# Arguments and factor contracted over all 128 rows, carried products first in their unit, Gelu called once early, last output stored in halves

## The chip, the cores and the metric

One core of a Trainium2 chip runs the whole program. The metric is the device time of one execution in microseconds (us), from start to end. A profiled execution also gives a span, from the first to the last instruction. TensorE does the matrix products (its weight loads are recorded apart), VectorE, ScalarE and GpSimd the elementwise work, and SyncE issues most transfers.

## The reference, cut to what matters

Eight sequences of 256 tokens and 256 channels go through one cross-attention layer with exponential gates (an mLSTM form) and one soft mixture of 16 experts.

```python
# attention: 8 heads of 32 channels; q is the normalised x, k = v = ctx
csum   = cumsum(log_sigmoid(ftilde))
Dtilde = tril(csum[:, None] - csum[None, :]) + itilde
D      = exp(Dtilde - max_d)
Ctilde = (q @ k.T) * D / TAU
H      = (Ctilde @ v) / (max(abs(sum(Ctilde)), exp(-max_d)) + 1e-6)
x      = x + groupnorm(H) * gn_w + gn_b
# mixture of experts: 16 experts of 16 slots
xn       = layernorm(layernorm(x)) * ln_gamma + ln_beta
logits   = unit(xn) @ unit(mu)
dispatch = softmax(logits, tokens);  combine = softmax(logits, experts and slots)
slot_out = gelu(dispatch.T @ xn @ w1 + b1) @ w2 + b2
x        = x + combine @ slot_out
```

## The kernel before, in words

Every engine has its own instruction list, written out by hand, and the lists meet only through semaphores (`wait_ge`, `then_inc`). A sequence b is cut into two chunks c of 128 tokens; v = 2b + c numbers the 16 chunks. There are four stages.

1. **Front**: X and ctx are loaded, normalised and transposed, and the gates are turned into rows. The transfers `MROW<-MHL` and `GROW<-GHL` put these rows where TensorE can use them, three pieces a number (bf16) so that their sum is exact enough.
2. **Attention** (the loop over v on TensorE). `scores(v)` is 8 products with 32 rows each (L777). `args(v, half)` builds the exponent for four heads in one bank: one product adds the causal mask (L739, 128 rows), one adds the row terms from MROW and GROW (L741, 64 rows: even sequences use partitions 0 to 63, odd ones 64 to 127). ScalarE takes the exponential (`decay`, L548), VectorE multiplies it into the scores (`cmul`, L1181). `pv(b, c)` is 8 products into 32 output columns each (L824); in the second chunk it also holds the two carried products (L817), which add what the first chunk hands on and stand between the two groups of four. `state` (L792, 128 rows) and `factor` (L801, 32 rows of REP and ROWS) make what is carried, `kv` and `qf` on VectorE (L1164, L1171) finish it, and `recon` (L841, L844) turns the heads back to tokens. `post_a`, `head_rs` (GpSimd, L458), `post_b`, `lstats` and `lnorm` normalise.
3. **Routing** (the loop over k). For each sequence the steps are spread over several k: transposes (L857, L879, L891, L901), logits (L867), the two softmaxes, slot inputs (L913). On VectorE a k holds, in this order, `edc`, `dnorm`, `ecT`, `colmax`, `rowmax`, and in the first k's also what is left of `post`, `lnorm` and `lstats` for the last sequences.
4. **Experts**: the products with W1 (L979), Gelu on ScalarE (L673), the products with W2 (L994), the combination (L1006), the last sum on VectorE (L1357) and the store (L337).

HSZ holds the Gelu results and must be zero elsewhere; ScalarE zeroes it as its first work (L506). MROW's constant rows and REP are made by ScalarE after the fourth copy of the front (L513, L515).

## Time and profile before

| | |
|---|---|
| median of 3 runs | 200.58 us (200.44 to 200.74) |
| the profiled execution | 201.24 us, span 199.5 us |
| TensorE busy | 176.7 us, 89% of the span |
| VectorE, ScalarE, GpSimd busy | 143.3, 101.6 and 82.6 us |

The profiled execution is 1.74 us longer than its span. In the rows, "32\*128" after MATMUL means 32 rows by 128 columns of TensorE's array in use; "idle before" in brackets is what the engine waited for. The stages lie at about 0 to 48 us (front), 48 to 113 us (attention), 113 to 167 us (routing) and 167 to 199.5 us (experts).

### The profile page before, as it was taken

How to read it: one execution, taken by the hardware profiler on the slowest of the kernel's cores; microseconds unless marked ns; L12 is line 12 of the kernel's file. 1: busy time of each engine (PE TensorE's matmuls, PEld its weight loads, DVE VectorE, ACT ScalarE, POOL GpSimd, SP SyncE). 2: the span in 40 equal slices, each digit the busy share in tenths (PEclk: the TensorE clock that was granted, in tenths of full speed). 3: DMA queues.
4: the chain of work that ended last, by engine and by line, in shares of the span. 5: the costliest groups of instructions: out<-in, count | busy, mean ns of one | idle time of the engine just before them, and what ended most of it. 6: DMA issues, size and time to landing. Idle time of an engine off the chain costs nothing.

```text
span 199.5 us, 4127 instructions
## 1 busy us (share of the span) xinstructions
PE 176.7 (89%) x1479; PEld 125.7 (63%) x1479; DVE 143.3 (72%) x378; ACT 101.6 (51%) x242; POOL 82.6 (41%) x115
## 2 busy tenths in 40 slices
PE   0539999997999999999999999399999988799992
PEld 0436566673557666666666788278999857466571
DVE  3489999996567568898989789998666840346543
ACT  6129459523956553555656658668976733500000
POOL 5176696944040548486966799611100000000000
PEclk9999999999999999999999999969999999999999
DMA  4996399100001000000000000000000000011333
GB/s 125 274 359 199 66 227 166 22 6 7 6 8 28 29 9 5 4 4 2 6 3 0 0 2 5 0 0 0 3 0 0 2 0 3 3 53 62 100 105 105
DMA packets 14181, 9.96 MB, mean 50 GB/s; under 512 B 5560, under 2 KB 14144, under 8 KB 14160
## 3 DMA queue, kind: packets, MB, share of 16 engines
q1 hardware_dynamic: 14128, 9.68, 19.1%
q8 instruction: 12, 0.20, 0.4%
q14 instruction: 9, 0.07, 0.1%
q10 hardware_dynamic: 32, 0.01, 0.0%
HBM read 7.39 MB, written 2.10 MB: 48 GB/s over the span
## 4 chain that ended last, share of the span: by engine, by line
PE 57%; DVE 27%; SPq 4%; DMA 4%; issue 3%; ACT 2%; POOL 1%; ACTq 0%; DVEq 0%
PE PS L1006 8%; PE PS L913 5%; PE PS L741 4%; PE PS L777 4%; PE PS L824 4%; PE PS L739 4%; PE PS L841 4%; PE PS L994 4%; PE PS L867 3%; DVE Q L1058 3%; DMA X<-in_x 3%; DVE VM L1035 3%; PE PS L817 2%; PE PS L792 2%; PE PS L844 2%
## 5 line engine op out<-in xcount | busy, mean ns | idle before, releaser
L458 POOL TENSOR_TENSOR SM<-SM,neghalf 128x16 f32<-128x16 f32 x8 | 23.5, 2936 | 5.1 <-DVE SM L1203 5.1
L415 POOL TENSOR_TENSOR X<-X,GNB 128x512 f32<-128x512 f32 x8 | 10.2, 1278 | 28.0 <-PE PS L777 28.0
L867 PE MATMUL PS<-MU,QKT 128*128 128x256 f32 x64 | 16.9, 412 | 0.6 <-ACT QKT L592 0.6
L548 ACT ACTIVATE D<-PS 128x512 f32<-128x512 f32 x16 | 9.6, 597 | 13.9 <-PE PS L741 9.9
L504 ACT COPY QKT<-PS 128x512 f32<-128x512 f32 x16 | 8.8, 586 | 14.9 <-PE PS L691 14.9
L701 PE MATMUL PS<-QKT,WZ 128*64 128x256 f32 x64 | 15.7, 391 | 0.0
L1006 PE MATMUL PS<-QKT,VE 128*128 128x256 f32 x64 | 15.7, 390 | 0.0
L867 PEld LDWEIGHTS PS<-MU,QKT 128*128 128x128 f32 x64 | 12.9, 207 | 2.9 <-issue 1.0
L548 ACT ACTIVATE C<-PS 128x512 f32<-128x512 f32 x16 | 9.6, 598 | 9.6 <-PE PS L741 9.4
L1006 PEld LDWEIGHTS PS<-QKT,VE 128*128 128x128 f32 x64 | 11.6, 189 | 4.2 <-issue 2.5
L1357 DVE SCALAR_TENSOR_TENSOR QKT<-PS,RCI,Q 128x256 f32<-128x256 f32 x16 | 7.0, 480 | 9.3 <-PE PS L1006 9.3
L1181 DVE TENSOR_TENSOR C<-PS,C 128x1024 f32<-128x1024 f32 x8 | 9.8, 1222 | 5.1 <-PE PS L777 5.1
L347 POOL TENSOR_TENSOR VE<-C,VM 128x248 f32<-128x248 f32 x16 | 10.8, 695 | 5.0 <-DVE VM L1045 5.0
L739 PE MATMUL PS<-late,identb 128*128 128x512 bf16 x30 | 11.5, 382 | 1.6 <-ACT C L548 0.7
L777 PE MATMUL PS<-QKT 32*128 32x128 f32 x256 | 12.2, 293 | 0.0
L701 PEld LDWEIGHTS PS<-QKT,WZ 128*64 128x64 f32 x64 | 8.4, 140 | 5.8 <-issue 2.0
L1181 DVE TENSOR_TENSOR D<-PS,D 128x1024 f32<-128x1024 f32 x8 | 9.8, 1222 | 2.9 <-PE PS L777 2.4
L689 PE MATMUL PS<-ident,Q 128*128 128x128 f32 x32 | 7.6, 324 | 4.8 <-DVE Q L1058 4.6
L741 PE MATMUL PS<-MROW,GROW 64*128 64x512 bf16 x30 | 11.6, 387 | 0.0
L841 PE MATMUL PS<-RP,HTS 128*128 128x132 f32 x64 | 11.4, 301 | 0.1
L913 PE MATMUL PS<-QKT 128*128 128x256 f32 x48 | 11.4, 379 | 0.0
L777 PEld LDWEIGHTS PS<-QKT 32*128 32x128 f32 x256 | 9.2, 184 | 3.2 <-issue 3.1
(182 smaller groups left out, 441.3 us busy)
## 6 DMA issues: line engine op xcount, KB each, us to landing
X<-in_x SPq DMA_DIRECT2D x8, 256.0 KB, 5.1
C<-in_ctx SPq DMA_DIRECT2D x16, 128.0 KB, 4.0
W<-in_L_ffn_w SPq DMA_DIRECT2D x4, 512.0 KB, 9.2
out<-QKT SPq DMA_DIRECT2D x8, 256.0 KB, 2.1
MROW<-MHL SPq DMA_DIRECT2D x24, 4.0 KB
MU<-in_L_ffn_mu SPq DMA_DIRECT2D x1, 256.0 KB, 5.1
B2R<-in_L_ffn_b SPq DMA_DIRECT2D x16, 16.0 KB, 1.7
GROW<-GHL SPq DMA_DIRECT2D x14, 6.0 KB
```

The costliest lines, as they stand in the source:

```text
L347: pool.tensor_tensor(VE[:, NC * b + c, :, 0:HD - 1], CX[c][:, b].rearrange("p (h v) -> p h v", h=H)[:, :, 0:HD - 1], VM[:, NC * b + c].uns ...
L458: pool.tensor_tensor(SM[:, u, 4], SM[:, u, 3], neghalf[:], ALU.pow).then_inc(gn_rs, 1)
L548: act.activation(DEC[b % 2][:, c, half:H:2, :], PS[:, arg_bank(v, half), :].rearrange("p (h i) -> p h i", h=HPC), ACT.Exp).then_inc(dec_sb, 1)
L701: mm = pe.matmul(PS[0:2 * GH, 2 + g, 0:SEQ], WZ[:, k, w:w + 2 * GH], QKT[:, NC * b:NC * b + NC, k, :], start=(b % GB == 0 and k == 0), sto ...
L739: pe.matmul(PS[:, bank, :].rearrange("p (j i) -> p j i", j=HPC), identb[:], late[:].unsqueeze(1).to_broadcast([P, HPC, P]), start=True, st ...
L741: pe.matmul(PS[:, bank, :].rearrange("p (j i) -> p j i", j=HPC), GROW[r0:r0 + KA, half, c * P:(c + 1) * P], MROW[r0:r0 + KA, HPC * half:HP ...
L777: mm = pe.matmul(PS[:, r, hh * P:(hh + 1) * P], QKT[rows, v, DC + hh, :], QKT[rows, v, hh, :], start=True, stop=True)
L841: pe.matmul(PS[:, bank, hh * HW:(hh + 1) * HW], HTS[:, b % 2, c, hh, :], RP[:, hh].rearrange("p r x -> p (r x)"), start=True, stop=True)
L867: mm = pe.matmul(PS[:, 1, c * ES:(c + 1) * ES], XNT[:, b % 2, k, c * P:(c + 1) * P], MU[:, k], start=(k == 0), stop=(k == DC - 1))
L913: mm = pe.matmul(PS[:, 5, k * ES:(k + 1) * ES], xnb(b)[:, c, k * P:(k + 1) * P], ED[:, b % 2, c], start=(c == 0), stop=(c == NC - 1))
L1006: mm = pe.matmul(PS[:, 4 + b % 2, c * D:(c + 1) * D], ECT[:, b, k, c * P:(c + 1) * P], SO[:, b % 2, k], start=(k == 0), stop=(k == EC - 1))
L1181: dve.tensor_tensor(d, PS[:, 0:HPC, 0:DC * P], d, ALU.mult).then_inc(c_sb, 1)
```

## The change

It makes seven edits.

- MROW and GROW get a second buffer instead of sharing 128 partitions between even and odd sequences, and the product of L741 runs over all 128 rows; the rows without data meet zeros in MROW.
- REP and ROWS get 128 rows (VectorE zeroes ROWS first), and the product of `factor` runs over all 128.
- The two carried products move to the head of `pv(b, 1)`, ahead of all eight products into 32 columns.
- HSZ, HTS and SQT share one buffer HOME. It is zeroed by GpSimd at the end of its list, no longer by ScalarE at the start. ScalarE makes REP and both copies of MROW's constant rows first of all.
- Gelu is called once on one column when k is 11, ahead of the last slot copies.
- The last sequence's store is cut into its two chunks.
- `lstats` of the last sequence moves on VectorE from k = 3 to the end of k = 4, its `lnorm` from 4 to 5, its `sqn` on ScalarE from 5 to 6.

```diff
-        HSZ = sb("HSZ", [P, NB, EP, 2 * S])
+        HOME = sb("HOME", [P, NB * EP * 2 * S])
+        HSZ = HOME[:].rearrange("p (b e m) -> p b e m", b=NB, e=EP)
+        HTS = HOME[:, 0:4 * NC * P].rearrange("p (u c k i) -> p u c k i", u=2, c=NC, k=2)
+        SQT = HOME[:, 4 * NC * P:8 * NC * P].rearrange("p (u c k i) -> p u c k i", u=2, c=NC, k=2)
...
-        MROW = sb("MROW", [P, H, SEQ], BF16)
-        GROW = sb("GROW", [P, 2, SEQ], BF16)
+        MROW = sb("MROW", [P, 2, H, SEQ], BF16)
+        GROW = sb("GROW", [P, 2, 2, SEQ], BF16)
-        IND = sb("IND", [P, 2, HPC])
-        INDS = sb("INDS", [P, HPC])
-        REP = sb("REP", [GH, GH, HD])
+        IND = sb("IND", [P, HPC])
+        REP = sb("REP", [P, GH, HD])
...
-        ROWS = sb("ROWS", [GH, 2, 4, P])
+        ROWS = sb("ROWS", [P, 2, 4, P])
...
-            sp.wait_ge(rows_ind, 1)
+            sp.wait_ge(rows_ind, 2)
...
-                r0 = RB * (b % 2)
                 for a in range(NS):
-                    sp.dma_start(MROW[r0 + a:r0 + a + 1], MHL[hb, b // GB, a, :]).then_inc(rows_in[b % 2], 16)
+                    sp.dma_start(MROW[a:a + 1, b % 2], MHL[hb, b // GB, a, :]).then_inc(rows_in[b % 2], 16)
                 for k in range(2 if b else 0):
                     hk = slice(H * (b % GB) + HPC * k, H * (b % GB) + HPC * k + HPC)
-                    sp.dma_start(GROW[r0 + NS:r0 + KR, k, :], GHL[hk, b // GB]).then_inc(rows_in[b % 2], 16)
+                    sp.dma_start(GROW[NS:KR, b % 2, k, :], GHL[hk, b // GB]).then_inc(rows_in[b % 2], 16)
...
             for b in range(NB):
-                sp.wait_ge(y_sb, NC * (b + 1))
-                sp.dma_start(out[b].rearrange("(c p) d -> p c d", p=P), Y[:, b % 2]).then_inc(y_out[b % 2], 16)
+                if b < NB - 1:
+                    sp.wait_ge(y_sb, NC * (b + 1))
+                    sp.dma_start(out[b].rearrange("(c p) d -> p c d", p=P), Y[:, b % 2]).then_inc(y_out[b % 2], 16)
+                else:
+                    for c in range(NC):
+                        sp.wait_ge(y_sb, NC * b + c + 1)
+                        sp.dma_start(out[b, c * P:(c + 1) * P], Y[:, b % 2, c]).then_inc(y_out[b % 2], 16)
             sp.wait_ge(y_out[0], 16 * (NB // 2))
-            sp.wait_ge(y_out[1], 16 * (NB // 2))
+            sp.wait_ge(y_out[1], 16 * (NB // 2 - 1 + NC))
...
-                                   pattern=[[-RB, 2], [-NS, HPC]], channel_multiplier=1).then_inc(ind_step, 1)
+                                   pattern=[[-NS, HPC]], channel_multiplier=1).then_inc(ind_step, 1)
                 pool.wait_ge(ind_step, 2)
                 pool.affine_select(out=IND[:], in_=IND[:], compare_op=ALU.is_gt, fill=0.0, base=2 * NS,
-                                   pattern=[[RB, 2], [NS, HPC]], channel_multiplier=-1).then_inc(ind_step, 1)
-                pool.wait_ge(ind_step, 3)
-                pool.tensor_tensor(INDS[:], IND[:, 0], IND[:, 1], ALU.add).then_inc(ind_step, 1)
+                                   pattern=[[NS, HPC]], channel_multiplier=-1).then_inc(ind_step, 1)
...
+            pool.wait_ge(rec_ps, NT)
+            pool.memset(HOME[:], 0.0).then_inc(hs_zero, 1)
...
-            act.activation(HSZ[:].rearrange("p b e m -> p (b e m)"), ident[:, 0:1].to_broadcast([P, NB * EP * 2 * S]),
-                           ACT.Copy, scale=0.0).then_inc(hs_zero, 1)
+            act.copy(REP[:], ident[:, 0:GH].unsqueeze(2).to_broadcast([P, GH, HD])).then_inc(rep_sb, 1)
+            act.wait_ge(ind_step, 3)
+            for u in range(2):
+                act.copy(MROW[:, u].rearrange("p (k j) n -> p k j n", k=2),
+                         IND[:].unsqueeze(1).unsqueeze(3).to_broadcast([P, 2, HPC, SEQ])).then_inc(rows_ind, 1)
             qk_copy(0)
...
-            act.wait_ge(ind_step, 4)
-            act.copy(MROW[:].rearrange("p (k j) n -> p k j n", k=2),
-                     INDS[:].unsqueeze(1).unsqueeze(3).to_broadcast([P, 2, HPC, SEQ])).then_inc(rows_ind, 1)
-            act.copy(REP[:], ident[0:GH, 0:GH].unsqueeze(2).to_broadcast([GH, GH, HD])).then_inc(rep_sb, 1)
...
+                if g == 0:
+                    act.wait_ge(rows_zero, 1)
+                act.activation(ROWS[0:GH, g, 2, :], G[0:GH, g, 0:P], ACT.Exp, bias=NM[0:GH, g, P - 1:P]).then_inc(tok_rows, 1)
+                act.activation(ROWS[0:GH, g, 3, :], NM[0:GH, g, P:SEQ], ACT.Exp, bias=M[:, g, P - 1:P]).then_inc(tok_rows, 1)
+                act.activation(ROWS[0:GH, g, 0:2, :], CM[:].rearrange("r (c i) -> r c i", c=NC), ACT.Exp,
                                scale=-1.0).then_inc(tok_rows, 1)
...
-                act.dma_start(GROW[NS:KR, k, :], GHL[HPC * k:HPC * k + HPC, 0]).then_inc(rows_in[0], 16)
+                act.dma_start(GROW[NS:KR, 0, k, :], GHL[HPC * k:HPC * k + HPC, 0]).then_inc(rows_in[0], 16)
...
-                if k == 5:
+                if k == 6:
                     sqn(NB - 1)
+                if k == NB + 3:
+                    act.activation(JNK[:, 0:1], ident[:, 0:1], ACT.Gelu)
...
-                k, r0 = 2 * v + half, RB * (b % 2)
+                k = 2 * v + half
...
-                pe.matmul(PS[:, bank, :].rearrange("p (j i) -> p j i", j=HPC), GROW[r0:r0 + KA, half, c * P:(c + 1) * P],
-                          MROW[r0:r0 + KA, HPC * half:HPC * half + HPC, c * P:(c + 1) * P],
+                pe.matmul(PS[:, bank, :].rearrange("p (j i) -> p j i", j=HPC), GROW[:, b % 2, half, c * P:(c + 1) * P],
+                          MROW[:, b % 2, HPC * half:HPC * half + HPC, c * P:(c + 1) * P],
                           start=False, stop=True).then_inc(arg_ps, 1)
...
                 if c == 1:
                     pe.wait_ge(kv_sb, b + 1)
                     pe.wait_ge(qf_sb, b + 1)
-
-                def carried(hh):
-                    return pe.matmul(PS[:, 6, (2 + hh) * P:(3 + hh) * P], KVS[:, b % 2, hh, :], QF[:, b % 2, hh, :],
-                                     start=(hh == 1), stop=(hh == 0))
+                    for hh in range(2):
+                        mm = pe.matmul(PS[:, 6, (2 + hh) * P:(3 + hh) * P], KVS[:, b % 2, hh, :], QF[:, b % 2, hh, :],
+                                       start=False, stop=False)
+                    mm.then_inc(ho_ps, 1)
                 for hh in range(2):
-                    if hh == 1 and c == 1:
-                        carried(0)
-                        carried(1).then_inc(ho_ps, 1)
                     for r in range(HPC):
                         mm = pe.matmul(PS[HD * r:HD * r + HD, 6, (2 * c + hh) * P:(2 * c + hh + 1) * P],
                                        VE[:, NC * b + c, HPC * hh + r, :], DEC[b % 2][:, c, 2 * r + hh, :],
-                                       start=(c == 0 or hh == 0), stop=(c == 0 or hh == 1))
+                                       start=(c == 0 and hh == 0), stop=(c == 1 and hh == 1))
                 mm.then_inc(hd_ps, 1)
...
-                    tr = pe.transpose(PS[:, bank, c0 + i * GH:c0 + (i + 1) * GH], ROWS[:, g, i, :], ident[0:GH, 0:GH])
+                    tr = pe.transpose(PS[:, bank, c0 + i * GH:c0 + (i + 1) * GH], ROWS[0:GH, g, i, :], ident[0:GH, 0:GH])
...
+            dve.memset(ROWS[:], 0.0).then_inc(rows_zero, 1)
...
                 if k == 3:
                     lnorm(NB - 2)
+                if k == 4:
                     lstats(NB - 1)
-                if k == 4:
+                if k == 5:
                     lnorm(NB - 1)
```

**TensorE, end of one sequence's second chunk, before.** L739 and L741 are the two products of `args`, L824 those of `pv` (written as four rows of eight where nothing stands between), L817 the carried ones, L841 and L844 `recon`, L792 `state`, L801 `factor`, L777 `scores`. From the second `args` of a chunk on:

```order
L739 MATMUL PS<-late,identb 128x512
L741 MATMUL PS<-MROW,GROW 128x512
L792 MATMUL PS<-VE,EK 128x128 x2
L801 MATMUL PS<-ROWS,REP 128x128 x2
L777 MATMUL PS<-QKT 128x128 x8
L739 MATMUL PS<-late,identb 128x512
L741 MATMUL PS<-MROW,GROW 128x512
L824 MATMUL PS<-D,VE 32x128 x4
L817 MATMUL PS<-QF,KVS 128x128 x2
L824 MATMUL PS<-D,VE 32x128 x4
L841 MATMUL PS<-RP,HTS 128x132 x2
L844 MATMUL PS<-RS,SQT 128x4 x2
```

**The same place after.** Here L745 and L747 are `args`, L822 the carried products, L827 `pv`, L798 `state`, L807 `factor`, L783 `scores`.

```order
L745 MATMUL PS<-late,identb 128x512
L747 MATMUL PS<-MROW,GROW 128x512
L798 MATMUL PS<-VE,EK 128x128 x2
L807 MATMUL PS<-ROWS,REP 128x128 x2
L783 MATMUL PS<-QKT 128x128 x8
L745 MATMUL PS<-late,identb 128x512
L747 MATMUL PS<-MROW,GROW 128x512
L822 MATMUL PS<-QF,KVS 128x128 x2
L827 MATMUL PS<-D,VE 32x128 x8
L844 MATMUL PS<-RP,HOME 128x132 x2
L847 MATMUL PS<-RS,HOME 128x4 x2
```

The carried products now follow `args` directly and the eight of `pv` stand together; the order is otherwise the same. The rows show the output's shape, not the rows of the array: L747 and L807 now use 128 of them, L741 used 64 and L801 used 32.

**VectorE, in k = 3 and k = 4 of routing, before.** L1247 is `lnorm` of the seventh sequence, which ends k = 3, L1224 to L1240 `lstats` of the eighth; with L1275 (`edc`) k = 4 begins.

```order
L1247 SCALAR_TENSOR_TENSOR XNQ<-XNQ,SS,BET 128x256 x2
L1224 BN_STATS ST<-Q 128x6 x2
L1227 BN_AGGR MV<-ST 128x2 x2
L1230 TENSOR_SCALAR SS<-MV 128x2
L1240 SCALAR_TENSOR_TENSOR XNQ<-Q,MV,GAM 128x256 x2
L1275 COPY QKT<-PS 128x512
L1261 RECIPROCAL DR<-DS 128x2
L1264 TENSOR_SCALAR QKT<-QKT,DR 128x256 x2
L1269 COPY VE<-PS 128x512
L1256 TENSOR_REDUCE DM<-PS 128x2
```

**The same place after.** L1251 is the same `lnorm`, L1279 to L1256 the steps of k = 4 from `edc` to `rowmax`, L1228 to L1244 `lstats` of the eighth sequence.

```order
L1251 SCALAR_TENSOR_TENSOR XNQ<-XNQ,SS,BET 128x256 x2
L1279 COPY QKT<-PS 128x512
L1265 RECIPROCAL DR<-DS 128x2
L1268 TENSOR_SCALAR QKT<-QKT,DR 128x256 x2
L1273 COPY VE<-PS 128x512
L1260 TENSOR_REDUCE DM<-PS 128x2
L1256 TENSOR_REDUCE SS<-QKT 128x2
L1228 BN_STATS ST<-Q 128x6 x2
L1231 BN_AGGR MV<-ST 128x2 x2
L1234 TENSOR_SCALAR SS<-MV 128x2
L1244 SCALAR_TENSOR_TENSOR XNQ<-Q,MV,GAM 128x256 x2
```

The four instructions of `lstats` now stand behind the five steps of k = 4 instead of ahead of them.

## Rows read from the trace of the kernel before

**Rows 1.** The chain that ended last, in order of time: start, length, piece.

```profile
47.83 0.39 PE PS L739
...
84.47 0.57 PE PS L824 x16
...
109.56 0.70 PE PS L777 x16
```

**Rows 2.** Two stretches: length, busy us (instructions) of PE, PEld, DVE, ACT, POOL; PEclk, DMA.

```profile
83.65:92.50 8.85, 8.73 (x101) 5.77 (x100) 7.70 (x19) 5.04 (x12) 7.05 (x6) 1.00 0.01 3
130.30:133.70 3.40, 3.40 (x10) 2.62 (x9) 3.37 (x12) 2.08 (x9) 0.86 (x1) 0.50 0.00 0
```

**Rows 3.** TensorE in one attention period: start us, us, engine, line, operation.

```profile
82.61 0.39 PE L741 MATMUL PS<-MROW,GROW 64*128 64x512 bf16 x1
...
83.78 0.38 PE L739 MATMUL PS<-late,identb 128*128 128x512 bf16 x1
...
85.89 0.38 PE L739 MATMUL PS<-late,identb 128*128 128x512 bf16 x1
86.20 0.39 PE L741 MATMUL PS<-MROW,GROW 64*128 64x512 bf16 x1
86.52 0.71 PE L792 MATMUL PS<-VE,EK 128*128 128x128 f32 x4
87.16 0.59 PE L801 MATMUL PS<-ROWS,REP 32*128 32x128 f32 x3
87.49 0.39 PE L777 MATMUL PS<-QKT 32*128 32x128 f32 x3
...
88.24 0.39 PE L739 MATMUL PS<-late,identb 128*128 128x512 bf16 x1
88.57 0.39 PE L741 MATMUL PS<-MROW,GROW 64*128 64x512 bf16 x1
88.88 0.42 PE L824 MATMUL PS<-D,VE 128*32 128x128 f32 x8
89.24 0.71 PE L817 MATMUL PS<-QF,KVS 128*128 128x128 f32 x4
```

**Rows 4.** TensorE timeline: two neighbours that both use 128 rows.

```profile
38.49 0.39 PE L751 MATMUL PS<-late,identb 128*128 128x512 bf16 x1
...
38.72 1.02 PE L753 MATMUL PS<-ident,G 128*128 128x512 f32 x2
```

**Rows 5.** VectorE timeline in the same period.

```profile
88.30 0.41 DVE L1171 TENSOR_TENSOR QF<-QKT,PS 128x256 f32<-128x256 f32 x1
```

**Rows 6.** ScalarE timeline: the first exponential behind the second `softplus`.

```profile
54.14 0.60 ACT L548 ACTIVATE C<-PS 128x512 f32<-128x512 f32 x1
```

**Rows 7.** Timelines of VectorE and TensorE where routing fills up.

```profile
131.17 0.74 DVE L1224 BATCH_NORM_STATS2 ST<-Q 128x6 f32<-128x256 f32 x2
...
133.04 0.68 DVE L1275 COPY QKT<-PS 128x512 f32<-128x512 f32 x1
...
136.15 0.87 DVE L1247 SCALAR_TENSOR_TENSOR XNQ<-XNQ,SS,BET 128x256 f32<-128x256 f32 x2
...
128.74 0.66 PE L901 MATMUL PS<-ident,QKT 128*128 128x128 f32 x4 [2.40 <-DVE QKT L1264]
...
133.74 0.60 PE L879 MATMUL PS<-ident,QKT 128*128 128x128 f32 x4
134.50 0.66 PE L901 MATMUL PS<-ident,QKT 128*128 128x128 f32 x4 [0.16 <-DVE QKT L1264]
...
139.99 0.60 PE L901 MATMUL PS<-ident,QKT 128*128 128x128 f32 x4
```

**Rows 8.** ScalarE timeline: the first Gelu of the experts.

```profile
170.17 1.28 ACT L673 ACTIVATE HSZ<-QKT 64x512 f32<-64x512 f32 x2 [1.53 <-DVE QKT L1338]
```

**Rows 9.** The end: VectorE's last sums, and the time the stores take to land.

```profile
196.01 0.88 DVE L1357 SCALAR_TENSOR_TENSOR QKT<-PS,RCI,Q 128x256 f32<-128x256 f32 x2 [0.85 <-PE PS L1006]
...
DMA to landing us min/median/max: 2.1/2.1/2.8
```

More of the change, by code:

```diff
@@ L46, in xattn_ffn @@
     EPC = P // S
-    RB = P // 2
     NS = 3
     KR = NS + NS * HPC
-    KA = RB
     HW = HPC * (HD + 1)
@@ L142, in xattn_ffn @@
         QF = sb("QF", [P, 2, DC, P])
-        HTS = sb("HTS", [P, 2, NC, 2, P])
-        SQT = sb("SQT", [P, 2, NC, 2, P])
         HB = sb("HB", [P, 2, NC, 2 * HW + H])
@@ L205, in xattn_ffn @@
         hs_zero = sem("hs_zero")
+        rows_zero = sem("rows_zero")
         hpb_sb = sem("hpb_sb")
@@ L528, in token_rows @@
                 act.wait_ge(row_step, 8 * g + 8)
-                act.activation(ROWS[:, g, 2, :], G[0:GH, g, 0:P], ACT.Exp, bias=NM[0:GH, g, P - 1:P]).then_inc(tok_rows, 1)
-                act.activation(ROWS[:, g, 3, :], NM[0:GH, g, P:SEQ], ACT.Exp, bias=M[:, g, P - 1:P]).then_inc(tok_rows, 1)
-                act.activation(ROWS[:, g, 0:2, :], CM[:].rearrange("r (c i) -> r c i", c=NC), ACT.Exp,
+                if g == 0:
[3 more added lines that the diff above has]
+                act.activation(ROWS[0:GH, g, 0:2, :], CM[:].rearrange("r (c i) -> r c i", c=NC), ACT.Exp,
                                scale=-1.0).then_inc(tok_rows, 1)
```

## Prediction

> **What bounds the kernel now.** I read the chain that ended last first. From 47.83 us, where the rows of the second sequence have landed, to the scores of the last chunk at 109.56 us, almost every piece of it is TensorE work [rows 1]. So attention is paced by TensorE. The busy times by stretch confirm it and show how far behind the next engine is: in one period of two chunks, 8.85 us long, TensorE is busy 8.73 us and VectorE 7.70 [rows 2]. TensorE's own rows in such a period then show what it spends the time on, and the timelines of ScalarE and VectorE what releases it. Behind attention comes a stretch in which routing fills up and VectorE leads; its end is taken up below. From there to the end TensorE leads again, and the tail is the last store.
>
> **What a change of array form costs.** The reader should look at distances between starts. L739 and L741 stream the same 512 bf16 columns, L739 over 128 rows and L741 over 64, and both take 0.38 to 0.39 us each: the rows used do not set the time. But L741 starts 0.31 us behind L739 (85.89 to 86.20) or 0.33 (88.24 to 88.57) [rows 3], while L753, which uses 128 rows as its forerunner L751 does, starts 0.23 us behind it for the same 512 columns [rows 4]. So a step from 128 rows to 64 costs about 0.09 us, and so does the step back: L792 starts 0.32 behind L741 [rows 3]. The Trainium skill says, on the page TensorEngine Tiling (Array Packing), section Key Properties, that a change of tiling mode drains the engine. By that rule each switch taken out pays, as these rows show.
>
> **Attention, one period** (two chunks, 8.85 us). The change takes out:
> - four steps L739 to L741: (0.31 + 0.33) x 2 less 4 x 0.23 = 0.36 us;
> - the step L741 to `state`: 0.32 less 0.23 = 0.09 us;
> - around the carried products. Before: L741 to `pv` 0.31 (88.57 to 88.88), four products 0.36 (88.88 to 89.24), the carried ones 0.64 (as the four of `state`, 86.52 to 87.16), four products 0.36: 1.67 us [rows 3]. After: 0.23 to the carried ones, 0.64 for them, and the undivided `pv` 0.57 [rows 1]: 1.44. That is 0.23 us.
> - `factor` brings nothing. Before, `state`, `factor` and `scores` take 0.64 + 1.08 = 1.72 us (86.52 to 88.24). The rows show why `factor` is cheap: the scores' first three instructions start at 87.49, when the last of `factor` has not ended, since they use other rows of the array [rows 3]. After, `state` no longer ends in a switch and its four take 0.11 each (three of L801 take 0.33, 87.16 to 87.49), `factor` takes 0.64 with its switch to the scores, and the scores alone 0.65 to 0.70 [rows 1]: 1.73 to 1.78. I take -0.03.
>
> The sum is 0.36 + 0.09 + 0.23 - 0.03 = 0.65 us a period.
>
> **Does another engine take it back?** ScalarE: L739 at 83.78 needs the exponential of what L741 made at 82.61 [rows 3]. This distance of 1.17 us stays, but it starts 0.09 us sooner like the rest, so nothing is lost. VectorE: a new period would be 8.20 us, its work is 7.70 [rows 2], so 0.5 us of idle time is left. The tight place is QF: it ends at 88.71 (88.30 + 0.41) [rows 5], 0.17 us ahead of `pv(b, 1)` at 88.88 [rows 3]. This wait stood at the head of the unit before too. `factor` now ends 1.0 us after the start of `state` instead of 1.3, but VectorE comes to `kv` straight from other work, so `qf` would end, by the same distances, about 4.7 us behind the odd scores, when TensorE too is at the carried products. It is close to a dead heat; I take 0.02 us off, 0.63 a period. From the first odd scores to the last there are six periods of this kind (56.5 to 109.5): 3.8 us.
>
> Ahead of them, TensorE is held at 47.83 by a transfer that nothing here hastens [rows 1], and then by ScalarE, whose exponential at 54.14 stands behind a `softplus` with two table loads [rows 6]. What ScalarE passes on is what its first two arguments gain, 0.2 us; the switches behind it give 0.2 more. So 0.4 us, and attention together 4.2. Bounds: 2.4, if VectorE gives half of each period back, and 4.7, if the first stretch gave its switches in full.
>
> **Filling of routing.** `lstats` of the last sequence, 131.17 to 133.04, is 1.87 us ahead of `edc`, `dnorm` and then TensorE's L901 at 134.50, which waits for it. If that were all, 1.87 us would go. But TensorE was not free much sooner: its L879 starts at 133.74 and takes 0.44 [rows 7] (four starts of 0.11, as L801's), so it would have been ready at 134.2. It was late because its clock was granted at 0.50, the lower of its two levels, from 130.3 to 133.7 [rows 2], behind an idle 2.40 us that ended at 128.74 [rows 7]. The idle time stays. So the gain lies between 0.3 us (the fall comes in the same place) and 1.87 (it does not come); the slow 3.4 us cost 1.7, and if part of them falls into the idle time, less. No row fixes the place, and I take the middle, 1.0 us. `lstats` goes behind k = 4, where TensorE needs 5.5 us from one L901 to the next (134.50 to 139.99, 5.3 without its waits) and VectorE 3.1 for the five steps (133.04 to 136.15) and 1.87 for `lstats`, 5.0 together [rows 7]: just covered. If the cover failed, the loss would be what sticks out, a few tenths.
>
> **The rest.** The last store: VectorE's two sums start at 196.01 and take 0.88, so the store can be issued at 196.9, and it lands 2.1 us on [rows 9]. In halves, the first is issued 0.44 us sooner and the second carries half the bytes. Below, the gain is nothing (the fixed part of 2.1 is all), above it is 0.44; most of a transfer of 256 KB is streaming, so I take 0.35. The early Gelu: the first real one waits 1.53 us for VectorE [rows 8], which hid the table load; nothing gained, and nothing lost as the call fits in ScalarE's wait for the last slot product. The front: ScalarE's long copies move into the time before the first transpose, VectorE's memset into its wait for X, and what leads there is VectorE and the transfers: nothing. If the ScalarE block lasted longer than that wait, the front would slip by the difference. GpSimd's zeroing of HOME comes when its list is empty, over 20 us before Gelu.
>
> **Sum.** 4.2 + 1.0 + 0.35 = 5.55 us. The profiled execution is 201.24 us (span 199.5 and 1.74 around it), which makes 195.7; it is 0.66 above the median of the runs, 200.58, against which the forecast is given: 195.0 us.
>
> **The rivals.**
> - *VectorE becomes the pace* (0.13). For it: 7.70 of 8.20 us and the dead heat at QF. Against: 0.5 us of idle time a period. It keeps 0.3 us a period: 0.4 + 1.8 + 1.0 + 0.35 = 3.55, 197.0 us.
> - *The overlap of `factor` and scores is worth more than the sum has it* (0.07). By the rows above, 0.2 us is lost in each of seven places, and if `state` keeps its 0.64, nothing comes back: 1.4 us less, 196.4 us. The Trainium skill says on TensorE: Matmul & The Clock Gate, Part 3, that products with few rows take as long as full ones and gain by running at once on different rows; this rule speaks against widening `factor`.
> - *The switches are not what costs* (0.09): the change does not do what it says, and L741 stays 0.31 behind L739 for another reason, its own weights. For it: only one kind of pair shows 0.23 [rows 4]. Then routing and the store remain: 1.35 us, 199.2 us.
> - *The clock does not fall at all* (0.12): 0.87 us more, 194.1 us.
> - *Slower* (0.04): the clock falls in the stretches where TensorE leads, for instance in routing behind 134.5 us. Each us at 0.50 costs 0.5 us; it decides from 11 us at that level. Against it: the one fall in the trace is 3.4 us long and follows idle time, and those stretches have almost none.
>
> **How the numbers follow.** The likeliest case, 195.0 us, gets 0.55. The range takes in the case without a fall and the ones at 196.4 and 197.0, with a few tenths of margin: 193.6 to 197.6. Left out are the ineffective switches and the slow case. A measurement of this kernel can tell about 0.2%, 0.4 us, from no change. Faster by more than that 0.93, within it 0.03, slower 0.04.
>
> **What would show it.** The 128-row successor of L741 0.23 us behind its forerunner, not 0.31; a period of 8.2 us; `pv(b, 1)` without a waiting time for QF; `scores` directly behind `factor` without overlapping it; the chunk at L901 (k = 5) starting 1 us sooner relative to the last scores; the granted clock in that stretch; the last landing 0.35 us sooner behind VectorE's last sum. I am wrong if VectorE appears in the chain within attention, or if the distances do not shrink.

## Result and the profile after

| | before | changed |
|---|---|---|
| median, same chip | 200.66 us (200.44 to 201.27, 4 runs) | 193.49 us (192.79 to 194.86, 4 runs) |
| the profiled execution | 201.24 us, span 199.5 | 194.86 us, span 193.1 |
| TensorE busy | 176.7 us | 169.5 us |
| one period of attention | 8.85 us | 7.92 us |

The ratio is 0.9646, 95% interval 0.9588 to 0.9705: 7.2 us faster by the medians, where 5.55 us were forecast. 195.0 us was predicted, with a range from 193.6 to 197.6; the measured median lies 0.11 us below the range. A second measurement of the same program on another chip, told below, gave 194.34 us and a ratio of 0.9672. On other chips some executions ran slower, at a lower granted clock and over 1.5% above the fastest of their kernel; the ratios leave them out.

The changed kernel spreads more than the one before on this chip: its four executions took 192.79, 193.22, 193.75 and 194.86 us, with mean granted clocks of 1.00, 1.00, 0.989 and 0.982. The profiled one is the slowest of them.

**One period of attention, after.** The timeline of TensorE, from the arguments ahead of `state` to the next odd scores (those of a sequence's second chunk); L745 and L747 are the lines that were L739 and L741, L798 is `state`, L807 `factor`, L783 the scores, L822 the carried products, L827 `pv`. One f32 product shows as two rows of work, so the two products of `state` are "x4"; "a group of four" below means such a pair.

```profile
81.89 0.38 PE L745 MATMUL PS<-late,identb 128*128 128x512 bf16 x1
82.11 0.38 PE L747 MATMUL PS<-MROW,GROW 128*128 128x512 bf16 x1
82.32 0.61 PE L798 MATMUL PS<-VE,EK 128*128 128x128 f32 x4
82.76 0.61 PE L807 MATMUL PS<-ROWS,REP 128*128 128x128 f32 x4
...
83.96 0.39 PE L745 MATMUL PS<-late,identb 128*128 128x512 bf16 x1
84.19 0.38 PE L747 MATMUL PS<-MROW,GROW 128*128 128x512 bf16 x1
84.40 0.61 PE L822 MATMUL PS<-QF,KVS 128*128 128x128 f32 x4
84.94 0.64 PE L827 MATMUL PS<-D,VE 128*32 128x128 f32 x16
85.52 0.72 PE L844 MATMUL PS<-RP,HOME 128*128 128x132 f32 x4
...
86.65 0.38 PE L747 MATMUL PS<-MROW,GROW 128*128 128x512 bf16 x1
86.95 0.73 PE L783 MATMUL PS<-QKT 32*128 32x128 f32 x16
```

Read starts against starts, beside [rows 3]. L747 uses 128 rows now, still takes 0.38 us, and starts 0.22 or 0.23 us behind L745, where it was 0.31 to 0.33. What follows L747 on 128 rows starts 0.21 us behind it (82.11 to 82.32); the odd scores, which use 32 rows, still start 0.30 us behind (86.65 to 86.95). The distances fall into two kinds by whether the form of the array changes; the experiments test that this is the reason.

**How full the engines are in it.** One period, odd scores to odd scores, and a stretch of routing; columns as in [rows 2].

```profile
79.03:86.95 7.92, 7.80 (x101) 5.75 (x100) 7.63 (x20) 5.04 (x13) 6.20 (x5) 1.00 0.01 3
121.40:128.10 6.70, 5.73 (x20) 5.10 (x21) 5.34 (x14) 2.47 (x9) 0.76 (x1) 0.50 0.00 0
```

VectorE has 7.63 us of work in a period of 7.92. It kept 1.15 us of slack before [rows 2] and keeps 0.29 now. The second row is the other thing to see: the granted clock is 0.50, 1.2 GHz, for the whole of a stretch in which routing fills up. Before, the fall was 3.4 us long [rows 2]; here it is about twice that.

**Where VectorE and TensorE meet.** VectorE's timeline in the same period.

```profile
83.95 0.41 DVE L1175 TENSOR_TENSOR QF<-QKT,PS 128x256 f32<-128x256 f32 x1
```

QF ends at 84.36, the carried products start at 84.40, 0.21 us behind L747 as everything else on 128 rows does: a dead heat, and TensorE shows no wait.

**Filling of routing, after.** TensorE's timeline; L904 is the line that was L901.

```profile
122.37 1.11 PE L904 MATMUL PS<-ident,QKT 128*128 128x128 f32 x4 [2.40 <-DVE QKT L1268]
...
124.99 3.47 PE L870 MATMUL PS<-MU,QKT 128*128 128x256 f32 x8
...
128.73 0.60 PE L904 MATMUL PS<-ident,QKT 128*128 128x128 f32 x4
```

The idle 2.40 us is the one of [rows 7], but the clock has fallen already at its end: the four of L904 take 1.11 us, where they took 0.66. TensorE reaches k = 5 without a wait, and VectorE, in its own timeline, waits for it instead:

```profile
128.93 0.69 DVE L1260 TENSOR_REDUCE DM<-PS 128x2 f32<-128x512 f32 x1 [2.11 <-PE PS L882]
```

**The first Gelu and the end.** ScalarE's timeline, then VectorE's, then the page's row of the last stores (KB each, us to landing).

```profile
158.50 1.28 ACT L671 ACT_TABLE_LOAD   x1
...
164.11 1.28 ACT L679 ACTIVATE HOME<-QKT 64x512 f32<-64x512 f32 x2 [2.83 <-DVE QKT L1343]
```

```profile
189.95 0.87 DVE L1362 SCALAR_TENSOR_TENSOR QKT<-PS,RCI,Q 128x256 f32<-128x256 f32 x2 [0.85 <-PE PS L1009]
```

```profile
out<-QKT SPq DMA_DIRECT2D x2, 128.0 KB, 1.8
```

The first Gelu waits 2.83 us for VectorE, 1.30 more than in [rows 8]: the table load has only become waiting time. From the start of the last sums to the end of the span 3.49 us passed before (196.01 to 199.5, [rows 9]), 3.15 now (189.95 to 193.1). A half lands 1.8 us behind its issue.

**The sum again.** Where the spans of the two profiled executions differ, cut at the same marks:

| stretch | before | after | gain | forecast |
|---|---|---|---|---|
| to the first L745 (before: L739) behind the landed rows | 47.83 | 46.99 | 0.84 | 0 |
| from there to the odd scores behind it | 8.71 | 8.15 | 0.56 | 0.4 |
| from there to the last scores, 12 chunks | 52.95 | 47.67 | 5.28 | 3.8 |
| last scores to L904 (before: L901) at k = 5 | 25.01 | 25.92 | -0.91 | 1.0 |
| from there to the end | 65.0 | 64.37 | 0.63 | 0.35 |
| sum | | | 6.40 | 5.55 |

No stretch hits. Attention gives 1.6 us more than forecast (5.84, not 4.2), routing 1.9 less in this execution, and the front moved though it was forecast not to. The experiments take attention first, then routing, the front and the end.

### The profile page after: what moved, and what is told of

It is laid out like the page before. It is cut to its first block, busy times and chain, and to the rows that moved or that the text cites. A ratio compares the mean times of both kernels' runs of the same rounds, so it can differ in the third digit from the quotient of the medians.

```text
span 193.1 us, 4131 instructions
## 1 busy us (share of the span) xinstructions
PE 169.5 (88%) x1479; PEld 126.4 (65%) x1479; DVE 145.5 (75%) x379; ACT 101.4 (53%) x243; POOL 84.7 (44%) x115
## 4 chain that ended last, share of the span: by engine, by line
PE 54%; DVE 25%; ACT 6%; SPq 5%; issue 3%; DMA 3%; POOL 2%; ACTq 0%; DVEq 0%
PE PS L1009 8%; PE PS L916 6%; PE PS L870 5%; PE PS L783 4%; PE PS L745 4%; PE PS L997 4%; PE PS L844 4%; DVE Q L1061 3%; PE PS L827 3%; PE PS L747 3%; DVE VM L1038 3%; DMA X<-in_x 2%; DVE ST L1053 2%; SPq L325 2%; PE PS L982 2%
## 5 line engine op out<-in xcount | busy, mean ns | idle before, releaser
L745 PE MATMUL PS<-late,identb 128*128 128x512 bf16 x30 | 11.4, 382 | 3.7 <-ACT C L552 1.6
L783 PEld LDWEIGHTS PS<-QKT 32*128 32x128 f32 x256 | 8.6, 185 | 5.3 <-issue 4.5
L783 PE MATMUL PS<-QKT 32*128 32x128 f32 x256 | 11.6, 296 | 0.0
L844 PE MATMUL PS<-RP,HOME 128*128 128x132 f32 x64 | 11.4, 301 | 0.2 <-ACT HB L569 0.2
L747 PE MATMUL PS<-MROW,GROW 128*128 128x512 bf16 x30 | 11.3, 378 | 0.0
```

The lines of the kernel that those rows point to most:

```text
L745: pe.matmul(PS[:, bank, :].rearrange("p (j i) -> p j i", j=HPC), identb[:], late[:].unsqueeze(1).to_broadcast([P, HPC, P]), start=True, st ...
L747: pe.matmul(PS[:, bank, :].rearrange("p (j i) -> p j i", j=HPC), GROW[:, b % 2, half, c * P:(c + 1) * P], MROW[:, b % 2, HPC * half:HPC * ...
L783: mm = pe.matmul(PS[:, r, hh * P:(hh + 1) * P], QKT[rows, v, DC + hh, :], QKT[rows, v, hh, :], start=True, stop=True)
L844: pe.matmul(PS[:, bank, hh * HW:(hh + 1) * HW], HTS[:, b % 2, c, hh, :], RP[:, hh].rearrange("p r x -> p (r x)"), start=True, stop=True)
```

## The experiments

Each run is the changed kernel with one thing altered, unless it says otherwise; ratios are to the kernel before on the same chip. The four runs that undo attention edits share one chip, the second measurement, `lstats` back, the added products and the last store share another, and the rest a third. A run with one clock fall more or less differs by a microsecond or two (below), so that for attention the period counts, and the time beside it.

### All attention edits undone

```diff
-                pe.matmul(..., GROW[:, b % 2, half, c * P:(c + 1) * P],
-                          MROW[:, b % 2, HPC * half: ...
+                pe.matmul(..., GROW[0:64, b % 2, half, c * P:(c + 1) * P],
+                          MROW[0:64, b % 2, HPC * half: ...
-                                   REP[:, n + HPC * hh: ...], ROWS[:, g, 3, :]
+                                   REP[0:GH, n + HPC * hh: ...], ROWS[0:GH, g, 3, :]
...
+                    if hh == 1 and c == 1:
+                        carried(0)
+                        carried(1).then_inc(ho_ps, 1)
```

> The changed kernel with the three TensorE edits of attention undone together: args over 64 rows again, factor over 32 rows, carried products between the two groups of four. Everything else as changed. In the changed kernel a period of two chunks takes 7.92 us where it took 8.85, and routing fills up behind it. Theory S (the change of array form is what cost): the period goes back to 8.85 us, and the time rises by about 0.93 x 6 + 0.5 = 6 us, to 199 to 200 us. Rival (part of the gain in attention comes from another edit, such as the shared buffer HOME or the earlier constant rows): the period stays below 8.7 us and the time rises by less than 4 us.

TensorE's timeline again shows 0.32 us from L745 to L747:

```profile
88.43 0.39 PE L745 MATMUL PS<-late,identb 128*128 128x512 bf16 x1
88.75 0.39 PE L747 MATMUL PS<-MROW,GROW 64*128 64x512 bf16 x1
```

The period is 8.85 us again (83.11 to 91.96), as before, with the second buffers and the constants of ScalarE still in place. The span was 200.0 us. The four executions took 201.74, 202.06, 205.2 and 205.36 us; the two faster ones, with mean granted clocks of 0.983, are more than the 199 to 200 us expected. The kernel before, on this chip, took 200.85 to 202.09 us in its executions at a clock of 0.982 or 0.983, and the two overlap. So the four other edits together bring nothing that these times can tell, and what the period gained is in these three and nowhere else.

### The changed kernel again, and one attention edit undone at a time

Nothing altered:

> The changed kernel once more, for the distribution of two things that differ between executions: the arrival of the third sequence's X (VectorE's third statistics began at 10.60 us in the trace of before and at 9.77 in that of the changed kernel) and TensorE's low clock where routing fills up. Theory V (both vary from one execution to the next and belong to neither kernel): the time spreads by some 2 us, and its slow executions are those with the lower mean clock. Rival (the front's 0.84 us is an effect of the change): the third statistics begin at 9.8 us again and never at 10.5.

The products of L747 over 64 rows:

> The changed kernel with the second product of args over 64 rows again (rows 0 to 63 of both buffers). Theory S with a price at entry: L745 to L747 is 0.31 to 0.33 us again instead of 0.22, the groups of state and of the carried products are entered by a change of form and begin 0.32 behind L747; the period rises by 4 x 0.10 + 2 x 0.10 = 0.6 us, to 8.5. Rival (the number of rows is not what costs, but the weights of L747): the distance stays at 0.22 us and the period at 7.92.

The carried products in the middle of `pv`:

> The changed kernel with only the carried products put back between the two groups of four. Theory S with a price at entry as well (a group of four 128-row products costs 0.44 us, 0.10 more if it is entered by a change of form and 0.10 more if it is left by one): the period rises from 7.92 by 0.34 us less what L747 to the next keeps, 0.1 to 0.34, so to 8.15 to 8.25 us, and the carried products take 0.64 us again instead of 0.54. Rival (the working of the forecast: the group costs 0.64 wherever it stands): the carried products take the same time in both places, and the period rises by no more than 0.15 us.

`factor` over 32 rows:

> The changed kernel with factor over 32 rows again. Theory S with a price at entry: state is left by a change of form again (0.54 for its group, entered without one), factor and scores overlap again (1.08 us together), against 0.44, 0.54 and 0.66 in the changed kernel: the period changes by 1.62 less 1.64, which is nothing, or at most 0.1 either way. Rival (the overlap of factor and scores is worth more than the switch): the period falls by 0.1 us or more. Second rival (VectorE now sets the period with 7.7 us of work): it does not move at all, whatever TensorE does.

| undone | period | us | ratio |
|---|---|---|---|
| nothing | 7.93 | 194.34 (193.92 to 195.22, 6 runs) | 0.9672 [0.9635, 0.9708] |
| 128 rows for L747 | 8.73 | 199.02 (198.64 to 200.27, 4 runs) | 0.9921 [0.9854, 0.9987] |
| carried products first | 8.27 | 195.56 (195.44, 195.68) | 0.9741 [0.9684, 0.9798] |
| 128 rows for `factor` | 7.90 | 194.22 (193.97, 194.48) | 0.9674 [0.9614, 0.9734] |

The first row comes from another chip than the other three, and two of these have two executions each; the periods, read from one trace each, are what is compared.

The timeline of TensorE with L747 over 64 rows:

```profile
93.80 0.39 PE L747 MATMUL PS<-MROW,GROW 64*128 64x512 bf16 x1
94.11 0.71 PE L798 MATMUL PS<-VE,EK 128*128 128x128 f32 x4
94.66 0.61 PE L807 MATMUL PS<-ROWS,REP 128*128 128x128 f32 x4
...
96.50 0.71 PE L822 MATMUL PS<-QF,KVS 128*128 128x128 f32 x4
97.14 0.64 PE L827 MATMUL PS<-C,VE 128*32 128x128 f32 x16
```

These are the rows that correct the prediction. A product of other form costs about 0.09 us ahead of itself, which was counted, and makes the *group of four behind it* 0.10 us longer, which the forecast had taken off for `state` but not for `factor` and the carried products. `state` takes 0.55 us here (94.11 to 94.66), 0.44 in the changed kernel (82.32 to 82.76); the carried ones 0.64 here, 0.54 there. The profile gives such a group 0.71 us where it is entered by a change of form and 0.61 where it is not. The edit is worth 0.80 us a period (8.73 less 7.93), where I had expected 0.6, and 5 of the 7 us in the time: 0.37 in the four steps to L747, 0.20 in the two steps behind it, to `state` and to the carried products, and 0.21 in these two groups.

The carried products in the middle cost 0.34 us a period, 0.23 were forecast; 8.27 lies just above the 8.15 to 8.25 expected of the run. TensorE's timeline there:

```profile
93.34 0.38 PE L747 MATMUL PS<-MROW,GROW 128*128 128x512 bf16 x1
...
94.01 0.71 PE L823 MATMUL PS<-QF,KVS 128*128 128x128 f32 x4
94.65 0.43 PE L830 MATMUL PS<-C,VE 128*32 128x128 f32 x8
95.01 0.72 PE L847 MATMUL PS<-RP,HOME 128*128 128x132 f32 x4
```

Again 0.64 (94.01 to 94.65) against 0.54. From L747 to the end of `pv` it is 1.67 us here and 1.33 in the changed kernel.

`factor` over 32 or 128 rows makes no difference, as forecast. TensorE's timeline with 32:

```profile
83.04 0.61 PE L798 MATMUL PS<-VE,EK 128*128 128x128 f32 x4
83.57 0.59 PE L807 MATMUL PS<-ROWS,REP 32*128 32x128 f32 x3
83.91 0.39 PE L783 MATMUL PS<-QKT 32*128 32x128 f32 x3
84.01 0.27 PE L807 MATMUL PS<-ROWS,REP 32*128 32x128 f32 x1
...
84.66 0.39 PE L745 MATMUL PS<-late,identb 128*128 128x512 bf16 x1
```

`state` is left by a change of form and takes 0.53; `factor` and scores together take 1.09 (83.57 to 84.66): 1.62. In the changed kernel it is 0.44 + 1.20 (82.76 to 83.96) = 1.64. The overlap with the scores is worth as much as the missing switch. The Trainium skill, on TensorE: Matmul & The Clock Gate, Part 3, says that products with few rows gain by running at once on different rows. The trace agrees that they run at once (the first scores at 83.91 lie ahead of the last of `factor` at 84.01), and shows here that it amounts to no more than one switch.

### lstats of the last sequence back ahead of dnorm

```diff
-                if k == 4:
                     lstats(NB - 1)
-                if k == 5:
+                if k == 4:
                     lnorm(NB - 1)
...
-                if k == 6:
+                if k == 5:
                     sqn(NB - 1)
```

> The changed kernel with lstats and lnorm of the last sequence back in k = 3 and k = 4, and its sqn back in k = 5. Theory L (lstats stands in VectorE's way to the k = 5 of TensorE, unless TensorE's low clock hides it): executions without the low clock become 1.87 us longer, those with it 0 to 0.5 us; over all, 0.5 to 1.5 us more than the changed kernel. Rival (it is hidden anyway): no difference, under 0.3 us.

It took 195.09 us (194.56 to 195.93, 6 runs), ratio 0.9699 [0.9666, 0.9732], 0.75 us more than the second measurement of the changed kernel (194.34); the intervals of the two ratios overlap, so the distances must tell. Both profiled executions have one fall of 3.41 us here. From the last scores to L904 at k = 5 it was 25.35 us, and 25.02 in the second measurement. So with a fall in place the move is worth 0.33 us in this distance, at the lower of my bounds (0.3).

TensorE's timeline shows the short wait that the move takes away:

```profile
128.85 0.66 PE L904 MATMUL PS<-ident,QKT 128*128 128x128 f32 x4 [0.30 <-DVE QKT L1268]
```

### Work for TensorE in the idle 2.4 us

```diff
+                if k == 4:
+                    for _ in range(4):
+                        pe.matmul(PS[:, 3, :], ident[:], ones[:].unsqueeze(1).to_broadcast([P, 4, P]),
+                                  start=True, stop=True)
                 if 4 <= k <= NB + 3:
                     p_edT(k - 4)
```

> The changed kernel with four products of 512 columns (ones against the identity, into a bank that is free) on TensorE ahead of k = 4 of routing, where it is idle for 2.4 us. Theory C (TensorE's clock falls behind this idle time and costs 1 to 3 us): the granted clock stays at its higher level in routing in every execution, and the time is at or below the fastest of the changed kernel's, 192.8 us on the chip of the first comparison. Rival (the added 1.7 us of work delays edT(0) and the clock falls for another reason): no gain, or 0.3 us slower.

TensorE's timeline, L962 being the added products:

```profile
120.11 3.60 PE L962 MATMUL PS<-ones,ident 128*128 128x512 f32 x8
123.54 0.60 PE L904 MATMUL PS<-ident,QKT 128*128 128x128 f32 x4
...
127.02 0.60 PE L904 MATMUL PS<-ident,QKT 128*128 128x128 f32 x4
```

193.12 us (192.94 to 193.75, 6 runs), ratio 0.9603 [0.9573, 0.9632]: 1.2 us faster than the changed kernel on the same chip, and the lowest median of all kernels here. The fall in routing is gone, though the added work makes the chunk at k = 4 start about 0.9 us late (20.47 us behind the last scores, not 19.56). The chunk at k = 5 comes 23.95 us behind them, not 25.02 or 25.92. The six executions lie within 0.8 us, with mean granted clocks of 0.997 to 1.00; those of the changed kernel on this chip lie within 1.3, at 0.982 to 0.991.

The same four products in the kernel *before*:

> The kernel before, with one addition: four products of 512 columns over 128 rows in TensorE's idle time ahead of the routing chunk k = 4. Theory: the lower clock level in routing costs about 1 us whatever attention does, so the kernel before gains about what the changed kernel gained from the same four products (1.2 us): 199.5 us beside 200.7, ratio 0.994 to 0.996, and no stretch at 0.50 in routing. Rival: the kernel before has VectorE leading in that stretch through lstats anyway (its first waits there are 131.17 to 133.04), so the clock costs it nothing: 200.5 to 200.9 us.

TensorE's timeline, L959 being the added products:

```profile
125.65 3.60 PE L959 MATMUL PS<-ones,ident 128*128 128x512 f32 x8
...
130.40 1.89 PE L867 MATMUL PS<-MU,QKT 128*128 128x256 f32 x8
...
133.99 0.66 PE L901 MATMUL PS<-ident,QKT 128*128 128x128 f32 x4 [1.26 <-DVE QKT L1268]
```

No change can be told: 200.64 us (200.2 to 205.44, 10 runs), ratio 1.0004 [0.9965, 1.0043], which leaves 0.7 us open on the side of a gain but not the 1.2 that I expected; the rival held. The clock stayed at 1.00 over the whole span and L867 took 1.89 us, not 3.56; but L901 at k = 5 then waits 1.26 us for VectorE, and starts 25.02 us behind the last scores (108.97 to 133.99), as in the kernel before (25.01). In that kernel the slow clock and `lstats` were two delays side by side that ended within 0.3 us of each other. Taking away only the clock fall gives nothing. Moving only `lstats` gives 0.33 us, read from 25.35 to 25.02; the kernel before stands at 25.01 without the move, since VectorE there lacks 0.3 us of idle time that every run with the changed routing but one has (the last run below). Both together give 1.06 (25.01 to 23.95), although the added products cost something themselves.

### The order of ScalarE's constants

```diff
-            act.copy(REP[:], ident[:, 0:GH] ...
-            act.wait_ge(ind_step, 3)
-            for u in range(2):
-                act.copy(MROW[:, u] ...
             qk_copy(0)
             qk_copy(1)
             qk_copy(2)
             qk_copy(3)
+            act.wait_ge(ind_step, 3)
+            for u in range(2):
+                act.copy(MROW[:, u] ...
+            act.copy(REP[:], ident[:, 0:GH] ...
```

> The changed kernel, with ScalarE's constants (MROW and REP) copied behind the first four qk copies as in the kernel before. Theory: the 0.84 us by which the profiled execution of the changed kernel was ahead at its third statistics is the arrival of X and not the order of ScalarE; so this kernel takes what the changed one takes, 194.3 us within 0.4, and its third statistics may begin anywhere between 9.75 and 10.6 us. Rival: the order gives it; then the third statistics begin at 10.5 us, the rows of the second sequence land 0.8 us later and the time is 0.8 us longer, 195.1 us.

194.12 us (192.72 to 194.54, 4 runs), ratio 0.9681 [0.9629, 0.9734], the same as the changed kernel; its third statistics began at 9.51 us, not at the 10.5 of the rival. Over all profiled executions this mark lies anywhere between 9.3 and 10.6 us, 10.60 and 10.08 with the front of the kernel before and 9.29 to 10.55 with the changed one (9.75 in the second measurement). The first L745 behind the landed rows starts 37.22 us behind the mark in the changed kernel (9.77 to 46.99) and 37.23 in the kernel before (10.60 to 47.83), and 37.43 with the old order (9.51 to 46.94). The 0.84 us of the front is the arrival of X in one execution, not the change; the order may be worth 0.2 us.

This profiled execution had no clock fall, with the changed routing as it is; TensorE's timeline:

```profile
122.33 0.66 PE L904 MATMUL PS<-ident,QKT 128*128 128x128 f32 x4 [2.40 <-DVE QKT L1268]
...
123.92 1.89 PE L870 MATMUL PS<-MU,QKT 128*128 128x256 f32 x8
...
126.23 0.66 PE L904 MATMUL PS<-ident,QKT 128*128 128x128 f32 x4
```

L904 at k = 5 starts 23.47 us behind the last scores. So the same routing has this distance at 23.47 us with no fall, 25.02 with a fall of 3.41 us, and 25.92 with one of 6.83: the gain of this edit over the 25.01 of before is +1.54, 0 or -0.91, by the clock alone. Where a fall of 3.41 us begins counts too, since what lies in the idle time costs nothing. It begins about 1.2 us behind the start of L904 at k = 4 in the second measurement. Three runs above have this routing too: with `factor` over 32 rows it begins 0.3 us behind that start and the distance is 24.80 us, with the carried products in the middle 0.3 us ahead of it and 24.60, with L747 over 64 rows 0.5 us ahead of it and 24.52. Most of the spread of the changed kernel comes from this.

### The store, the Gelu, and ROWS

The last store whole, and Gelu's table loaded late:

> The changed kernel with the last store whole again and without the early Gelu. Theory T (halves save the streaming of the first half, 128 KB at the 350 GB/s of the store before: 0.35 to 0.4 us; the Gelu table is hidden in both places): from VectorE's last sum to the end 0.35 to 0.4 us longer than in the changed kernel (2.3 us there), and ScalarE's first Gelu waits for VectorE as before. Rival (the gain of 0.63 us behind k = 5 is the store's alone): 0.6 us longer.

194.28 us (193.47 to 195.51, 6 runs), ratio 0.9667 [0.9628, 0.9707]; in time no difference can be told. In the profile it can: from the start of the last sums to the end 3.51 us (190.19 to 193.7), 3.15 and 3.17 with halves. The halves give about 0.35 us, as forecast. Gelu's table alone:

> The changed kernel without the early call of Gelu in routing, so that the table is loaded ahead of the first real Gelu. Theory: the first Gelu waits 1.5 to 2.8 us for VectorE, and the load of 1.28 us fits in it: no change, 194.3 us within 0.3. Rival: the load now ends behind VectorE's data, and up to 1.3 us are lost: 195.6 us.

ScalarE's timeline, the first Gelu:

```profile
163.77 1.28 ACT L677 ACTIVATE HOME<-QKT 64x512 f32<-64x512 f32 x2 [1.53 <-DVE QKT L1341]
```

194.36 us (194.15 to 194.53, 4 runs), ratio 0.9686 [0.9646, 0.9726]. Behind the load the first Gelu still waits 1.53 us for VectorE. The early call is worth nothing, as forecast.

ROWS zeroed by GpSimd instead of VectorE:

```diff
-            dve.memset(ROWS[:], 0.0).then_inc(rows_zero, 1)
...
+                pool.memset(ROWS[:], 0.0).then_inc(rows_zero, 1)
                 pool.memset(late_f[:], 0.0).then_inc(late_step, 1)
```

> The changed kernel with ROWS zeroed by GpSimd instead of VectorE, so that VectorE's program has the same number of instructions ahead of lnorm of the last sequence as the kernel before. Theory A: the 0.27 us of idle time marked issue on VectorE ahead of that lnorm, which every profile of the changed program shows and the kernel before does not, hangs on the place of the instruction in VectorE's program; it goes away or moves, and from the last scores to the first chunk of routing 19.25 us pass instead of 19.57. Theory B: it has to do with what ScalarE or GpSimd do at that time; then it stays and 19.57 us pass. In time 0 to 0.3 us: 194.0 to 194.3 us.

195.57 us (194.81 to 195.9, 4 runs), ratio 0.9741 [0.9694, 0.9788]: not the 0 to 0.3 us less that I expected, but 1.2 us more than the changed kernel's 194.34 on another chip, and 1.2 and 1.5 more than the runs with Gelu's table late (194.36) and the old order on ScalarE (194.12) on this one. X arrived as before (third statistics at 9.82 us, 9.77 in the changed kernel), but GpSimd's memset takes 0.97 us and stands ahead of `late`; the last rows land at 47.99 us (46.13 + 1.86) instead of 46.94 (45.09 + 1.85), and behind the waits there the clock falls, where the changed kernel is granted 1.00 over the same stretch. GpSimd's timeline, and the stretch behind 49 us with the columns of [rows 2]:

```profile
24.91 0.97 POOL L363 MEMSET ROWS<- 128x1024 f32 x1
```

```profile
49.00:53.00 4.00, 3.67 (x12) 2.50 (x12) 0.75 (x2) 2.91 (x5) 0.00 (x0) 0.57 0.04 8
```

The front has no slack on GpSimd at this place, and some on VectorE, where the same memset stands at 2.01 us in a wait for X.

The run was made for another question. Every profile of the changed program and of its variants but one has 0.27 or 0.28 us of idle time marked "issue" on VectorE, time in which it waits for nothing that the profile shows (here the changed kernel's timeline), ahead of the `lnorm` that makes TensorE wait 2.40 us:

```profile
110.57 0.17 DVE L1207 SCALAR_TENSOR_TENSOR SM<-HB,SM 128x16 f32<-128x16 f32 x1
111.01 0.88 DVE L1251 SCALAR_TENSOR_TENSOR QKT<-QKT,SS,BET 128x256 f32<-128x256 f32 x2 [0.27 <-issue]
```

and in this kernel, with one instruction fewer in VectorE's program, the idle time is gone:

```profile
112.50 0.18 DVE L1207 SCALAR_TENSOR_TENSOR SM<-HB,SM 128x16 f32<-128x16 f32 x1
112.59 0.88 DVE L1251 SCALAR_TENSOR_TENSOR QKT<-QKT,SS,BET 128x256 f32<-128x256 f32 x2
```

From the last scores to the chunk at k = 4 it is 19.24 us (104.73 to 123.97), 19.25 before, and 19.56 to 19.59 in the changed program. Theory A held in this one run, in which GpSimd's list changed as well: the 0.3 us go with the place of an instruction in VectorE's program. Why is open; what happens at that place was not tried.

## Why the prediction missed its range

**Attention: the mechanism was right, one size was wrong.** The four steps to L747 gave 0.37 us (0.36 forecast), the one to `state` 0.11 (0.09), and two steps behind L747 that were not in the sum 0.03. The term that failed is the length of a group of four on 128 rows. The prediction took 0.64 us for the carried ones after the change, "as the four of `state`", from [rows 3], and 0.64 for `factor` with its switch to the scores; but the 0.64 in [rows 3] is of a group entered by a change of form, and holds about 0.10 of it. Entered without one it takes 0.54, and 0.44 if it is left without one too. So the carried products gave 0.34 instead of 0.23, and `state`, `factor` and the even scores behind them gave 0.08 instead of -0.03. Together 0.93 us a period, not 0.65. The rival that `factor` loses its overlap did not come: its loss of 0.11 is paid by the same switch.

Six periods of 0.93 would be 5.6 us, and 5.28 came; a single wait of 0.27 us makes up the difference. The prediction had said that ScalarE would lose nothing; once in the changed kernel TensorE does wait for it, where ScalarE makes the second set of ROWS ahead of the exponential. The timeline of TensorE shows it; the kernel before has no wait of TensorE at that place:

```profile
64.02 0.38 PE L745 MATMUL PS<-late,identb 128*128 128x512 bf16 x1 [0.27 <-ACT D L552]
```

**VectorE did not take it back.** The dead heat at QF was forecast and is there, with no wait in the period shown. The 0.02 us taken off for it were not needed.

**Routing: the bounds were too narrow, and the middle was not a value.** The prediction had 0.3 us for a fall in the same place and 1.87 for none, and took 1.0 between. The runs showed -0.91 with a fall twice as long, which lies outside my bounds, 0 to 0.5 with one fall, and +1.54 with none; none shows the 1.0 of the sum. The remark that part of the fall may come in the idle time was right. The lower bound left out the 0.3 us that VectorE's program loses ahead of k = 4. The medians hold a mixture of these outcomes; the two executions of the changed kernel at a full clock are the 192.79 and 193.22 us. The rival "the clock does not fall", given 0.12, gave 194.1 us with the same mis-sized period; with attention's 1.6 us more it is 192.5.

**The store** gave its 0.35, but the reason given for it, that most of a transfer of 256 KB is streaming, is not what the traces show: with half the bytes it still takes 1.8 us to land instead of 2.1, so the size was part luck. **Gelu** brought nothing, as forecast, and **`factor`** nothing by itself. Behind k = 5, 0.3 us more came. I read it so that the transposes of that chunk are no longer held up by VectorE, which the slow stretch had let run ahead (from k = 5 to 6 it is 5.20 us after the fall, 5.49 before, and 5.48 in the execution without a fall). **The front** was forecast at nothing, and the run with the old order bears it out to 0.2 us: the 0.84 us is how the transfer of X fell in two executions.

Taken together: the profiled execution, 201.24 less 6.40 or 194.84 us, would have lain inside the range. The median stands 1.37 us lower, since two of its four executions, at a mean clock of 1.00, had no fall; with attention's extra 1.6 us that puts 193.49 just below 193.6. The front's 0.84 us in the profiled execution is luck. A range that was to hold both the clock's outcomes and the bounds of attention (4.7 us where 5.84 came) had to begin lower.

## What to carry to other kernels

Price a change of array form on both sides: here about 0.09 us in the distance to the next product, and 0.10 in the length of the group that is entered by it; take a group's length only from a place where it is entered as it will be. Where two delays end together, as the slow clock and `lstats` did, an experiment that removes one of them proves nothing against the other. Where an idle stretch of TensorE drops the clock in some executions and not in others, the forecast needs the outcomes with a chance each, and four spare products may be worth more than the edit: here they gave 1.2 us.

## What the runs showed of the chip that I had not expected

- The granted clock fell to 0.50 around the same idle 2.4 us for 3.41 us in some executions, for 6.83 in others of the same program, and not at all in two that had a mean clock of 1.00; with the long fall and without one, the distance from the last scores to k = 5 is 25.92 and 23.47 us.
- One instruction more in VectorE's program went with 0.27 us of idle time, marked "issue", in front of an instruction 109 us later, the same one in every profile that has it.
- Two f32 products of 128 rows over 128 columns (four rows of work) take 0.44, 0.54 or 0.64 us from start to start, by whether the form of the array changes on neither side, on one or on both. The Trainium skill says on TensorEngine Tiling (Array Packing), Key Properties, that a change of tiling mode drains the engine. The trace agrees that the change costs time, here about 0.1 us at either end.
